# A two-layer graph attention network with a quantised FFN on one core: the FFN rebuilt, and the first edge layer's normalisation moved to ScalarE

## The chip, the cores and the metric

The kernel runs on one core of a Trainium2 chip. The metric is the device time of one execution in microseconds (us); lower is better. The core's engines work side by side and meet at semaphores: PE (TensorE, matrix products; PEld is its loading of weights), DVE (VectorE), ACT (ScalarE), POOL (GpSimd) and SP (SyncE, which here only issues DMAs). Each engine works off its own instructions in the order in which they are written. An instruction that waits therefore holds up everything behind it on its engine.

## What is computed

```python
# N = 10000 nodes of width D = 768, E = 5000 edges sorted by dst, H = 8 heads of HD = 96, L = 2 layers
def gatv2_layer(x, Ws, bs, Wd, bd, attn, src, dst):
    hs = (x @ Ws + bs).reshape(N, H, HD)
    hd = (x @ Wd + bd).reshape(N, H, HD)
    hs_e = hs[src]
    e = jax.nn.leaky_relu(hs_e + hd[dst], SLOPE)
    logits = jnp.einsum('ehd,hd->eh', e, attn)
    m = jax.ops.segment_max(logits, dst, num_segments=N)
    ex = jnp.exp(logits - m[dst])
    s = jax.ops.segment_sum(ex, dst, num_segments=N)
    alpha = ex / s[dst]
    out = jax.ops.segment_sum(alpha[..., None] * hs_e, dst, num_segments=N)
    return jax.nn.elu(out).reshape(N, DM)
...
h = _layernorm(x)
for l in range(L):
    h_new = gatv2_layer(h, Wsrc[l], bsrc[l], Wdst[l], bdst[l], attn[l], src, dst)
    h = layer_norm(h_new + h, ln_w[l], ln_b[l])
x = x + layer_norm(h, on_w, on_b)
...
x0 = _layernorm(x)                                # FFN, hidden width F = 48
xq = round(clip(x0 / mean(alpha_a1), -8, 7))
x1 = xq @ wq1.T * alpha_w1 * mean(alpha_a1) + b1
x1 = clip(gelu(x1), -10, 10)
hq = round(clip(x1 / mean(alpha_a2), -8, 7))
x = x + hq @ wq2.T * alpha_w2 * mean(alpha_a2) + b2
```

## The kernel before

Five stages follow one another, each ended by a barrier.

**Preparation** (lines 157 to 518) brings weights and edges into form. SP loads the FFN's small vectors, then fills the edge tables. DVE and ACT split the four 768x768 weight matrices into two half-precision parts each. The FFN's second weight is stored as three bf16 parts in w2p, 65 rows by 3 by 768: 48 rows of weights, zeros, and row 64 for the bias.

**Node stage** (lines 520 to 720): 40 blocks of 256 nodes (128 partitions, G = 2 nodes each). Most nodes have no incoming edge, so for every node the kernel computes what it would be without edges: a first layer norm, two more with weights, and a last one whose result is added to x. DVE makes the passes over the data (lines 621 to 656), ACT the sums and the squares (lines 697, 711), PE adds x and a bias into pX in PSUM (lines 600, 602). Each DVE iteration works on three blocks at once, two steps apart: the last norm of block i-6, the second of i-4, the first of i-2. The small instruction minus (line 667) turns the sums into means, and ACT's squares wait for it; DVE's var (line 645) waits for the squares. SP writes x_table and h_table, and stat_table with mean and 1/deviation of x for the first norm.

**Edge layers 0 and 1** (edge_layer): 40 tiles of 128 edges. POOL gathers the rows of source and target by indirect DMA (XS, XD), in layer 0 from x together with the rows of stat_table (SS, SD). In layer 0 DVE normalises both sides of tile t+2 in the function normalise (line 1238), as (row + SS[0]) * SS[1]. ACT (high, line 1156) and DVE (low, line 1232) split each row into two half-precision parts XH, SP transposes these by DMA (line 1031), PE multiplies them with the weights into pZ (line 1103, 72 matmuls a tile). ACT copies pZ to HS and ZC, DVE makes leaky relu, attention logits and the running maximum, ACT the exponential (line 1206). DVE multiplies HS with the softmax weights (line 1254), ACT copies it to half precision (VHI, line 1165), PE sums over the edges of a node into pA, ACT divides (GA, line 1200). The last row of GA goes by an SP DMA into row 0 of the next tile's HS (line 1036), since a node's edges may run on into the next tile. Then U (elu and residual, lines 1280, 1283), ACT's squares of U (lines 1170, 1173), the norm on DVE (lines 1330, 1334; in layer 1 also 1339, 1342), and POOL scatters U into h_table or x_table (line 1087). In layer 1 a gather with addition (line 1072) first adds x to U.

Each engine's body handles several tiles in one iteration i, as i.of(k) says: k = 1 is the next tile, k = -4 the one four back. The order inside a body is written by hand.

**FFN** (lines 737 to 925): 40 blocks of 256 nodes. DVE makes the statistics of the rows fX (lines 893 to 900), POOL the factor and offset (lines 799 to 805), ACT applies them (fY, line 856), DVE clips and rounds (lines 904, 907), PE transposes (line 821), ACT copies to fXT (line 864), PE makes the hidden product (line 829), ACT gelu (line 871), DVE four small instructions (lines 912 to 920), PE the output product with three parts of the weights (line 839), ACT copies it out of PSUM (fOC, line 878), POOL adds fX (line 795), and SP stores fX, the same buffer into which it was loaded.

The helper pipeline unrolls a body eight times in a hardware loop, with straight code ahead of it for (tail // 8 + 1) * 8 steps:

```python
def pipeline(eng, body, first, steps, lead, tail, unroll=UNROLL):
    lo = (tail // unroll + 1) * unroll
    hi = (steps - lead) // unroll * unroll
```

## Time and profile before

| | us |
|---|---|
| median of three runs | 2218.13 (2215.67 to 2222.96) |
| the profiled execution | 2223.58 |
| its span, first to last instruction | 2221.8 |
| DVE busy | 1916.2 (86%) |
| PE busy | 1724.9 (78%) |
| ACT busy | 1250.0 (56%) |
| POOL busy | 857.8 (39%) |

Busy times overlap, and each is a sum over stages with different limits. The spans of the stages are, from the span's start: preparation to 62 us, node stage to 590, edge layer 0 to 1220, edge layer 1 to 1916, FFN to the end. Rows of the trace give start, duration, engine and line; what stands in square brackets is the idle time of the engine before the row, and what ended it.

### The profile page before, as it was taken

How to read it: one execution, taken by the hardware profiler on the slowest of the kernel's cores; microseconds unless marked ns; L12 is line 12 of the kernel's file. 1: busy time of each engine (PE TensorE's matmuls, PEld its weight loads, DVE VectorE, ACT ScalarE, POOL GpSimd, SP SyncE). 2: the span in 40 equal slices, each digit the busy share in tenths (PEclk: the TensorE clock that was granted, in tenths of full speed). 3: DMA queues.
4: the chain of work that ended last, by engine and by line, in shares of the span. 5: the costliest groups of instructions: out<-in, count | busy, mean ns of one | idle time of the engine just before them, and what ended most of it. 6: DMA issues, size and time to landing. Idle time of an engine off the chain costs nothing. (4 is left out here: it accounts for less than half of the span.)

```text
span 2221.8 us, 31194 instructions
## 1 busy us (share of the span) xinstructions
PE 1724.9 (78%) x8259; PEld 847.5 (38%) x8259; DVE 1916.2 (86%) x3929; ACT 1250.0 (56%) x2962; POOL 857.8 (39%) x874
## 2 busy tenths in 40 slices
PE   0166666666599999999992799989999993189897
PEld 0011111111155555545551354445444551045453
DVE  6599999999569999999996389989899998399996
ACT  3566666665145555555553255655565564277775
POOL 0000000000264555555521224545445543388886
PEclk9998555555599999999996899999999996555655
DMA  5565656552375566656641767978888872446663
GB/s 185 194 200 187 199 188 196 190 189 115 114 163 110 127 137 134 136 124 139 139 98 50 176 104 136 157 131 154 141 157 150 156 141 59 145 185 227 229 233 121
DMA packets 341095, 339.67 MB, mean 153 GB/s; under 512 B 280039, under 2 KB 291216, under 8 KB 340962
## 3 DMA queue, kind: packets, MB, share of 16 engines
q1 hardware_dynamic: 309986, 228.56, 41.5%
q0 software_dynamic: 27520, 100.26, 18.5%
q10 hardware_dynamic: 3456, 9.44, 1.3%
q8 instruction: 40, 0.66, 0.1%
q14 instruction: 93, 0.76, 0.1%
HBM read 161.18 MB, written 123.78 MB: 128 GB/s over the span
## 5 line engine op out<-in xcount | busy, mean ns | idle before, releaser
L1103 PE MATMUL L_pZ<-W,L_hT 128*128 128x384 f16 x5760 | 1005.4, 330 | 0.0
L1103 PEld LDWEIGHTS L_pZ<-W,L_hT 128*128 128x128 f16 x5760 | 542.0, 99 | 397.2 <-issue 71.1
L602 PE MATMUL pX<-X,ident 128*128 128x384 f32 x320 | 260.0, 915 | 0.0
L600 PE MATMUL pX<-bias,pick 15*128 15x384 bf16 x160 | 78.1, 488 | 226.1 <-DVE Y L626 193.5
L1042 POOL MEMSET L_GA<- 1x768 f32 x2 | 1.5, 728 | 593.0 <-POOLq L121 593.0
L1200 ACT ACTIVATE L_GA<-L_pA,L_rs 128x96 f32<-128x96 f32 x720 | 167.8, 348 | 4.8 <-DVE L_rs L1293 4.3
L600 PEld LDWEIGHTS pX<-bias,pick 15*128 15x128 bf16 x160 | 15.7, 98 | 397.4 <-issue 249.6
L1099 PE MATMUL L_pZ<-bias,pick 15*128 15x384 bf16 x320 | 106.0, 331 | 62.7 <-DMA L_hT<-L_XH 62.7
L711 ACT ACTIVATE junk_sq<-Y,minus 128x768 bf16<-128x768 f32 x160 | 147.0, 920 | 6.8 <-DVE minus L667 6.8
L839 PE MATMUL fpO<-w2p,fHQ 65*128 65x384 bf16 x480 | 146.2, 487 | 2.0 <-ACT fOC L878 2.0
L711 ACT ACTIVATE junk_sq<-X,minus 128x768 bf16<-128x768 f32 x80 | 74.1, 927 | 129.9 <-DVE minus L667 129.9
L795 POOL TENSOR_TENSOR fX<-fOC,fX 128x1536 f32<-128x1536 f32 x40 | 137.4, 3435 | 18.8 <-ACT fOC L878 18.2
L1165 ACT ACTIVATE L_VHI<-L_HS 128x776 f16<-128x776 f32 x80 | 68.0, 850 | 131.9 <-DVE L_HS L1254 131.9
L1072 POOL DMA_INDIRECT L_U<-in_x_dram,L_idx_r x40 | 72.3, 1808 | 173.2 <-DVE L_U L1342 169.9
L1087 POOL DMA_INDIRECT h_table<-L_U,L_idx_o x40 | 47.3, 1183 | 212.3 <-DVE L_U L1334 212.3
L1187 ACT ACTIVATE L_vlog<-L_var 128x2 f32<-128x2 f32 x81 | 16.5, 203 | 198.4 <-DVE L_var L1287 198.4
L821 PE MATMUL fpT<-identb,fXQ 128*128 128x128 bf16 x480 | 55.0, 299 | 93.3 <-DVE fXQ L907 93.1
L1182 ACT ACTIVATE L_HS<-L_pZ 128x384 f32<-128x384 f32 x160 | 73.8, 477 | 84.5 <-PE L_pZ L1103 84.4
L893 DVE BATCH_NORM_STATS2 f_stats<-fX 128x6 f32<-128x384 f32 x160 | 77.6, 547 | 39.5 <-DMA fX<-x_table 30.2
L1121 PE MATMUL L_pA<-L_VHI,L_M 128*128 128x388 f16 x160 | 55.3, 346 | 60.0 <-DVE L_VLO L1268 60.0
L1156 ACT ACTIVATE L_XH<-L_XS 128x768 f16<-128x768 f32 x80 | 67.0, 838 | 61.2 <-DMA L_XS<-h_table,L_idx_s 24.2
L602 PEld LDWEIGHTS pX<-X,ident 128*128 128x128 f32 x320 | 79.1, 306 | 52.1 <-issue 52.1
(199 smaller groups left out, 3792.4 us busy)
## 6 DMA issues: line engine op xcount, KB each, us to landing
X<-in_x_dram SPq DMA_DIRECT2D x39, 768.0 KB, 6.6
h_table<-Y SPq DMA_DIRECT2D x39, 768.0 KB, 4.0
x_table<-Y SPq DMA_DIRECT2D x39, 768.0 KB, 4.7
fX<-x_table SPq DMA_DIRECT2D x39, 768.0 KB, 4.3
out_dram<-fX SPq DMA_DIRECT2D x39, 768.0 KB, 3.3
L_KR<-tile_rows SPq DMA_DIRECT2D x80, 64.0 KB, 3.2
L_hT<-L_XH SPq DMA_TRANSPOSE x320
stage<-in_L_gnn_Wsrc_dram ACTq DMA_DIRECT2D x12, 384.0 KB, 4.7
```

Of the source, the lines that this page charges most:

```text
L600: eng.matmul(pX[:, g, h, 0:HALF], pick[:, 2 * L, :], bias[:, h * HALF:(h + 1) * HALF], start=True, stop=False)
L602: op = eng.matmul(pX[:, g, h, 0:HALF], ident[:, :], X[c][:, g, h * HALF:(h + 1) * HALF], start=False, stop=True)
L711: op = eng.activation(junk_sq[:, 2 * level + g, :], rows_in[b.slot(8)][:, g, :], ACT.Square, bias=minus[:, q, level, g:g + 1], accum_out=s ...
L795: eng.tensor_tensor(xb[:, :, :], OC[b.slot(2)][:, :, :], xb[:, :, :], ALU.add).then_inc(s_fin, 1)
L839: op = eng.matmul(pO[:, g, h, 0:HALF], HQ[q][:, g * P:(g + 1) * P], w2p[:, part, h * HALF:(h + 1) * HALF], start=part == 0, stop=part == 2)
L893: op = eng.bn_stats(stats[:, q, g, h, :], X[c][:, g, h * HALF:(h + 1) * HALF])
L1072: eng.indirect_dma_start(U[c][:, :], None, x_in, bass.IndirectOffsetOnAxis(ap=idx_r[:, c:c + 1], axis=0), bounds_check=N - 1, oob_is_err=F ...
L1099: eng.matmul(pZ[:, h, 0:HALF], pick[:, 2 * layer + side, :], bias[:, h * HALF:(h + 1) * HALF], start=start, stop=False, skip_group_check=True)
L1103: op = eng.matmul(pZ[:, h, 0:HALF], hT[side][part][slot][:, c, :], W[side][wpart][:, c, h * HALF:(h + 1) * HALF], start=False, stop=c == K ...
L1165: eng.activation(VHI[t.slot(2)][:, :], HS[t.slot(4)][:, :], ACT.Copy).then_inc(s_vhi, 1)
L1182: eng.activation(HS[t.slot(4)][:, h * HALF:(h + 1) * HALF], pZ[:, h, 0:HALF], ACT.Copy, scale=Z_SCALE).then_inc(s_hscopy, 1)
L1200: op = eng.activation(GA[q][:, a:z], pA[:, bank, a - bank * VH:z - bank * VH], ACT.Copy, scale=rs[:, q, h:h + 1])
```

## The change

- The node stage also makes mean and deviation of each result row, as a fourth level of the means and squares, and writes ffn_table: offset and factor for the FFN's first norm, the factor already divided by the quantiser's step. The sum comes as an accumulator output of the instruction that makes the result. stat_table now holds offset (mean times factor) and factor instead of mean and factor.
- Edge layer 1 makes the same for the rows that it writes: ACT sums U after the gather with addition, squares it an iteration later, makes the pair so, and POOL scatters it into ffn_table.
- In edge layer 0 the gathered rows are normalised by ACT in one activation, with offset and factor as they stand in SS and SD.
- The FFN loads a block's factors with its rows (fS), has no statistics any more, applies them on ACT an iteration earlier, and DVE adds the output product from PSUM to fX, into four result buffers fO. POOL has no work in the FFN's loop. The hidden layer stands twice, in rows 0 to 47 and 64 to 111 of HQ, so that two of the three parts of the second weight (w2a) are multiplied in one matmul, with the bias rows 112 to 114; w2b is the third part. The four small DVE instructions become three.
- The tails are longer by one step in the node stage and by two in edge layer 1.

```diff
@@ node stage, vector
                                 y[:, g, :].rearrange("p (h d) -> p h d", h=2), rstd[:, p, 3 * G + g:3 * G + g + 1],
-                                pX[:, g, :, 0:HALF], ALU.mult, ALU.add)
+                                pX[:, g, :, 0:HALF], ALU.mult, ALU.add, accum_out=total[:, q, 3, g:g + 1])
...
+                    if (b := i.of(-6)).inside(NB):
+                        eng.wait_ge(s_x1, b.n + 1)
+                    if (b := i.of(-8)).inside(NB):
+                        eng.wait_ge(s_ffn, b.n + 1)
@@ node stage, scalar
-                    for level, b in ((0, i), (1, i.of(-2)), (2, i.of(-4))):
+                    for level, b in ((0, i), (1, i.of(-2)), (2, i.of(-4)), (3, i.of(-6))):
...
+                    if (b := i.of(-7)).inside(NB):
+                        eng.wait_ge(s_new, n + 5)
+                        wait(eng, s_fout[b.slot(2)], b.turn(2) * 16)
+                        op = eng.activation(ffn_stat[:, b.slot(2), :, 1], rstd[:, q, 4 * G:5 * G], ACT.Copy,
+                                            scale=step1[:, 1:2])
+                        op.then_inc(s_fr, 1)
+                        eng.wait_ge(s_fr, b.n + 1)
+                        for g in range(G):
+                            op = eng.activation(ffn_stat[:, b.slot(2), g, 0:1], minus[:, 1 - q, 3, g:g + 1], ACT.Copy,
+                                                scale=ffn_stat[:, b.slot(2), g, 1:2])
+                        op.then_inc(s_ffn, 1)
@@ FFN, tensor
-                                for part in range(3):
-                                    op = eng.matmul(pO[:, g, h, 0:HALF], HQ[q][:, g * P:(g + 1) * P],
-                                                    w2p[:, part, h * HALF:(h + 1) * HALF], start=part == 0,
-                                                    stop=part == 2)
+                                eng.matmul(pO[:, g, h, 0:HALF], HQ[q][0:FF + 3, g * P:(g + 1) * P],
+                                           w2a[:, h * HALF:(h + 1) * HALF], start=True, stop=False)
+                                op = eng.matmul(pO[:, g, h, 0:HALF], HQ[q][0:F, g * P:(g + 1) * P],
+                                                w2b[:, h * HALF:(h + 1) * HALF], start=False, stop=True)
@@ FFN, vector
+                    if (b := i.of(-5)).inside(NB):
+                        xb = X[b.slot(8)]
+                        eng.wait_ge(s_o, b.n + 1)
+                        wait(eng, s_out[b.slot(4)], b.turn(4) * 16)
                         for g in range(G):
+                            op = eng.tensor_tensor(O[b.slot(4)][:, g, :].rearrange("p (h d) -> p h d", h=2), pO[:, g, :, 0:HALF],
+                                                   xb[:, g, :].rearrange("p (h d) -> p h d", h=2), ALU.add)
+                        op.then_inc(s_fin, 1)
@@ edge_layer, gpsimd
+            if (t := i.of(-8)).inside(ET) and final:
+                c = t.slot(4)
+                wait_apart(eng, s_passed, (s_so, t.n + 1))
+                eng.indirect_dma_start(ffn_table, bass.IndirectOffsetOnAxis(ap=idx_o[:, c:c + 1], axis=0), so[:, c, :],
+                                       None, bounds_check=N - 1, oob_is_err=False).then_inc(s_soput[c], 16)
@@ edge_layer, scalar
+            eng.wait_ge(arrived, turn * 32 + 32)
+            eng.activation(data[:, :], data[:, :], ACT.Identity, bias=stat[:, 0:1], scale=stat[:, 1:2]).then_inc(
+                s_nrm[side], 1)
@@ edge_layer, vector
+                if final and roots_due(i):
+                    eng.wait_ge(s_sq, i.of(-4).n + 1)
...
+                if final and (b := i.of(-6)).inside(ET):
+                    eng.wait_ge(s_xsum, b.n + 1)
+                if final and (b := i.of(-8)).inside(ET):
+                    eng.wait_ge(s_so, b.n + 1)
```

ACT in edge layer 0, one iteration of the loop from ZC's first half to the conversion of XD; before:

```order
L1210 ACTIVATE L_ZC<-L_pZ 128x384
L1214 ACTIVATE L_EX<-L_GA 128x768
L1217 ACTIVATE L_ZC<-L_pZ 128x384
L1147 REGISTER_ALU
L1156 ACTIVATE L_XH<-L_XS 128x768
L1165 ACTIVATE L_VHI<-L_HS 128x776
L1170 ACTIVATE L_junk_sq,L_square<-L_U,L_minus 128x768
L1156 ACTIVATE L_XH<-L_XD 128x768
```

The same place now:

```order
L1248 ACTIVATE L_ZC<-L_pZ 128x384
L1252 ACTIVATE L_EX<-L_GA 128x768
L1176 ISA
L1177 ACTIVATE L_XS<-L_XS,L_SS 128x768
L1257 ACTIVATE L_ZC<-L_pZ 128x384
L1176 ISA
L1177 ACTIVATE L_XD<-L_XD,L_SD 128x768
L1159 REGISTER_ALU
L1168 ACTIVATE L_XH<-L_XS 128x768
L1187 ACTIVATE L_VHI<-L_HS 128x776
L1192 ACTIVATE L_junk_sq,L_square<-L_U,L_minus 128x768
L1168 ACTIVATE L_XH<-L_XD 128x768
```

The two normalisations (L1177) stand on either side of ZC's second half, ahead of the conversion of the next tile's XS.

ACT in edge layer 1, from VHI to the logarithm; before:

```order
L1165 ACTIVATE L_VHI<-L_HS 128x776
L1170 ACTIVATE L_junk_sq,L_square<-L_U,L_minus 128x768
L1173 ACTIVATE L_junk_sq,L_square<-L_U,L_minus 128x768
L1156 ACTIVATE L_XH<-L_XD 128x768
L1182 ACTIVATE L_HS<-L_pZ 128x384 x2
L1187 ACTIVATE L_vlog<-L_var 128x2
```

And now, on to the start of GA:

```order
L1187 ACTIVATE L_VHI<-L_HS 128x776
L1192 ACTIVATE L_junk_sq,L_square<-L_U,L_minus 128x768
L1195 ACTIVATE L_junk_sq,L_square<-L_U,L_minus 128x768
L1198 ACTIVATE L_junk_sq,L_square<-L_U,L_minus 128x768
L1206 ACTIVATE L_so<-L_rstd,step 128x1
L1208 ACTIVATE L_so<-L_minus,L_so 128x1
L1168 ACTIVATE L_XH<-L_XD 128x768
L1214 ISA
L1215 ACTIVATE L_HS<-L_pZ 128x384
L1214 REGISTER_ALU
L1215 ACTIVATE L_HS<-L_pZ 128x384
L1220 ACTIVATE L_vlog<-L_var 128x3
```

A third square (L1198) and the pair so (L1206, L1208) came in ahead of the conversion of XD; behind the exponential, before GA, stands the new sum (L1227).

DVE in the FFN's loop, one block; before:

```order
L893 BN_STATS f_stats<-fX 128x6 x4
L897 BN_AGGR f_mv<-f_stats 128x2 x2
L900 TENSOR_SCALAR f_var<-f_mv 128x2
L904 TENSOR_SCALAR fY<-fY 128x1536
L907 TENSOR_SCALAR fXQ<-fY 128x1536
L912 TENSOR_SCALAR fHG<-fHG 48x256
L914 TENSOR_SCALAR fHG<-fHG,step 48x256
L917 TENSOR_SCALAR fHG<-fHG 48x256
L920 TENSOR_SCALAR fHQ<-fHG 48x256
```

One block now:

```order
L897 TENSOR_TENSOR fO<-fpO,fX 128x768 x2
L903 TENSOR_SCALAR fY<-fY 128x1536
L906 TENSOR_SCALAR fXQ<-fY 128x1536
L912 TENSOR_SCALAR fHG<-fHG,step 112x256
L915 TENSOR_SCALAR fHG<-fHG 112x256
L918 TENSOR_SCALAR fHQ<-fHG 112x256
```

The statistics went, and the addition of the output product came to their place.

## Rows read from the trace of the kernel before

**Rows 1.** Windows by stage: stretch, us; busy us (count) by engine; PEclk; DMA share; GB/s

```profile
62.00:590.00 528.00, 318.86 (x480) 94.75 (x480) 484.67 (x916) 317.05 (x812) 0.00 (x0) 0.65 0.55 179
...
1220.00:1916.00 696.00, 582.89 (x3280) 306.93 (x3280) 581.88 (x1205) 366.52 (x962) 305.31 (x319) 0.92 0.74 136
1916.00:2222.00 306.00, 250.82 (x1200) 138.18 (x1200) 252.87 (x520) 210.95 (x281) 237.38 (x205) 0.56 0.54 201
```

**Rows 2.** Windows of steady stretches: edge layer 0, FFN (engines: PE, PEld, DVE, ACT, POOL)

```profile
1960.00:2187.00 227.00, 206.09 (x994) 113.34 (x993) 207.17 (x430) 173.22 (x233) 196.56 (x166) 0.58 0.60 220
...
650.00:820.00 170.00, 169.91 (x992) 91.81 (x991) 162.84 (x353) 98.58 (x260) 89.72 (x91) 1.00 0.59 124
```

**Rows 3.** Timeline of one block of the node stage

```profile
307.41 0.93 ACT L711 ACTIVATE junk_sq<-X,minus 128x768 bf16<-128x768 f32 x1 [3.48 <-DVE minus L667]
...
312.85 0.19 ACT L711 ACTIVATION_READ_ACCUMULATOR junk_sq<-Y,minus 128x1 f32 x1
...
315.43 0.16 DVE L645 TENSOR_SCALAR var<-square 128x2 f32<-128x2 f32 x1
...
319.42 0.17 DVE L667 TENSOR_SCALAR minus<-total 128x6 f32<-128x6 f32 x1
```

**Rows 4.** Groups by line (count | busy, mean ns | idle before), and timeline of layer 0

```profile
L1238 DVE TENSOR_SCALAR L_XS<-L_XS,L_SS 128x768 f32<-128x768 f32 x40 | 27.1, 679 | 8.3 <-DMA L_SS<-stat_table,L_idx_s 8.3
L856 ACT ACTIVATE fY<-fX,f_nm,f_r 128x768 f32<-128x768 f32 x80 | 77.8, 1021 | 27.6 <-POOL f_nm L805 27.3
...
906.20 0.49 ACT L1217 ACTIVATE L_ZC<-L_pZ 128x384 f32<-128x384 f32 x1 [0.96 <-PE L_pZ L1103]
```

**Rows 5.** Timeline of one tile of edge layer 1

```profile
1639.71 0.85 ACT L1165 ACTIVATE L_VHI<-L_HS 128x776 f16<-128x776 f32 x1 [1.91 <-DVE L_HS L1254]
...
1642.30 0.83 ACT L1156 ACTIVATE L_XH<-L_XD 128x768 f16<-128x768 f32 x1
...
1643.93 0.95 DVE L1232 SCALAR_TENSOR_TENSOR L_XH<-L_XD,L_XH 128x768 f16<-128x768 f32 x1
...
1646.87 0.20 ACT L1187 ACTIVATE L_vlog<-L_var 128x2 f32<-128x2 f32 x1 [2.99 <-DVE L_var L1287]
...
1649.33 0.54 SPq L1036 DMA_DIRECT2D L_HS<-L_GA  x1
...
1654.63 0.85 ACT L1165 ACTIVATE L_VHI<-L_HS 128x776 f16<-128x776 f32 x1 [2.43 <-DVE L_HS L1254]
```

**Rows 6.** DVE's waits, 1280 to 1860 us (total, times, longest); landing of L_HS

```profile
DVE L_HS L1254 <- DMA L_HS<-L_GA: 14.7, 8, 3.2
DVE L_HS L1247 <- issue: 7.4, 2, 4.4
...
DMA to landing us min/median/max: 1.7/3.1/7.4
```

**Rows 7.** Timeline, POOL at the end of edge layer 1

```profile
1909.00 1.04 POOL L1087 DMA_INDIRECT x_table<-L_U,L_idx_o  x1 [5.06 <-DMA L_U<-in_x_dram,L_idx_r]
```

**Rows 8.** Timeline, PE in the FFN, from one block's transposes to the next

```profile
2189.34 1.46 PE L821 MATMUL fpT<-identb,fXQ 128*128 128x128 bf16 x12 [0.37 <-DVE fXQ L907]
...
2192.13 4.02 PE L839 MATMUL fpO<-w2p,fHQ 65*128 65x384 bf16 x12
...
2195.95 1.49 PE L821 MATMUL fpT<-identb,fXQ 128*128 128x128 bf16 x12
```

**Rows 9.** DVE: groups by line, and f_var's durations (ns min/median/max, first and last start)

```profile
L626 DVE SCALAR_TENSOR_TENSOR Y<-Y,rstd,pX 128x768 f32<-128x768 f32 x80 | 77.3, 1008 | 7.7 <-PE pX L602 7.7
...
L904 DVE TENSOR_SCALAR fY<-fY 128x1536 f32<-128x1536 f32 x40 | 39.2, 979 | 4.7 <-ACT fY L856 4.7
L914 DVE TENSOR_SCALAR fHG<-fHG,step 48x256 f32<-48x256 f32 x40 | 13.8, 346 | 1.4
...
L900 DVE TENSOR_SCALAR f_var<-f_mv x40: 168/961/2214, 1926.1 to 2185.9; 128x2 f32<-128x2 f32 x40
```

**Rows 10.** Timeline, one of SP's small loads in the preparation

```profile
6.35 1.38 SPq L230 DMA_DIRECT2D aw<-in_L_ffn_alpha_w_dram  x1
```

294 lines of the change are left out of this document (146 added, 148 removed).

## The prediction

> **What bounds the kernel now.** I read the busy shares by stage first [rows 1]. The node stage, edge layer 1 and the FFN take 528, 696 and 306 us. In the node stage DVE is busy 92% of the time. In layer 1 both PE and DVE are at 84%, and in the FFN both at 82%. A busy share can't separate two engines that alternate, so I read steady stretches next [rows 2]. In edge layer 0 PE is busy for all of 170 us at the full clock, and its 992 matmuls at 82 a tile make 12.1 tiles of 14.1 us: PE bounds it, with DVE just behind. In the FFN the granted clock is 0.58, mostly its lower level of 1.2 GHz. PE is busy 206 of 227 us, and its 994 matmuls at 30 a block make 33.1 blocks, so 6.85 us a block. Then I read single cycles in order of time: a block of the node stage [rows 3], a tile of layer 0 [rows 4], a tile of layer 1 [rows 5, 6], and the FFN on PE and DVE [rows 8, 9]. In layer 1 DVE goes from one large instruction to the next in a tile of 14.9 us (VHI comes at 1639.71 in this tile, and at 1654.63 in the next), while PE needs the 14.1 us of layer 0.
>
> **Preparation.** SP gets two more small loads of the FFN's weights ahead of the edge tables. The same loads cost 1.38 us for the slower one now [rows 10], and DVE later waits for the edge tables. The bound is 0 to 2.8 us; I take 1.5, the slower one once, since the time of a repeated load is mostly issue. The four memsets, the second copy of w1T and the six placing DMAs lie beside the conversion of the weights.
>
> **Node stage, per block.** ACT gets two more squares (level 3) and the three small instructions of ffn_stat; stat takes one more. DVE gets no instruction, only an accumulated sum in two that exist. ACT's squares begin at 307.41, as soon as minus is there; DVE makes the next minus at 319.42, 12.1 us behind the one before. The read of the sixth square's sum begins at 312.85; DVE wants the squares at 315.43 [rows 3]. With half of that read, six squares take 5.5 us, 0.92 each; two more end at 314.9, and 0.5 us of cover is left. The small ones (0.19 us and less each) come behind the squares, where DVE doesn't wait until its next minus, 4 us later. So nothing in steady state; I take 1 us over the stage for the accumulator reads, with bounds 0 and 6.4 (80 reads of 0.08). SP now waits for ffn_stat ahead of the load of X, the write of x_table and the write of h_table. That load moves some 7 us back, but is issued two blocks, 24 us, ahead of its use. At the end one more step runs after the last block: two squares (1.84), the small chain on DVE and ACT, a DMA. I take 4 us. Node stage: +5.
>
> **Edge layer 0, per tile.** DVE loses both normalisations, 2 x 0.68 = 1.36 us; ACT gets them at the price of the same function with factor and offset from a tile, 1.02 us each [rows 4]. DVE isn't what PE waits for here, so the gain is covered by PE [rows 2]. The first one lands in the 0.96 us in which ACT waits for PE before ZC's second half [rows 4]. The second pushes the copy of XS to half precision back by 1 us, into the time in which ACT waits for DVE's product HS. At the start ACT must wait for both sides' statistics before it converts the first XS, and I add 1.5 us; where DVE comes late to PE after a jump of the loop, its new room gives back 0.5. Layer 0: +1, bounds -5 and +15 (0.4 us a tile if ACT is late for PE).
>
> **Edge layer 1, per tile.** This is the part against the change. ACT's sequence VHI, two squares, XH of XD runs beside five DVE instructions, and DVE then wants that XH [rows 5]. XH starts at 1642.30, would be done at 1643.13, and DVE takes it at 1643.93: 0.8 us of cover. The change puts a third square (0.92) and two dependent small instructions (of the kind of the logarithm, 0.20 us [rows 5]; the second starts when the first has ended and half overlaps with what follows, so 0.34) ahead of it. 1.26-0.78 = 0.48 us, and the cover is gone: DVE, which is the bound, waits that long. 38 tiles make 18 us. Queued behind it on ACT are the copies of HS, for which PE waits, but PE has 0.8 us of room in a tile. Next ACT gets the sum of the gathered rows, 0.83 us with its read, ahead of GA. It waits for the gather with addition, which lands about when ACT comes there. GA's row 127 goes by DMA into row 0 of the next HS. That DMA is issued at 1649.33. DVE's product HS uses it one instruction of 1 us ahead of VHI at 1654.63, so 4.3 us later, and its landing takes 1.7 to 7.4 us, 3.1 at the median [rows 6]. Eight times of 36 it is late already, 14.7 us in all. With 0.83 us less, eight late ones cost 6.6 us more and a few new ones are late; I take 8. GpSimd's extra scatter has room. At the end POOL alternates gather, 5 us of waiting, scatter [rows 7], and now a further small scatter; the statistics of the last tile come behind its gather. I take 4. The longer tail means straight code for 16 tiles instead of 8, so one jump back of the loop (3.7 us on DVE, of 7.4 in two [rows 6]) is gone: -3. Sum +27, bounds 0 (ACT catches up) and +60.
>
> **FFN, per block.** At half clock PE takes 2.79 us for transposes and hidden product and 3.82 for the output product of 12 matmuls [rows 8]. Eight instead of twelve take 2.55, so 5.34 in all. ACT loses the copy out of PSUM and is no bound. DVE loses the statistics, the wait inside f_var (0.96 us at the median for two numbers a partition, which take 0.17 at the least [rows 9]; POOL's long addition runs at the time) and one of the four clips. It takes on the addition from PSUM, for which the nearest row is the instruction that reads pX, 1.0 us each with 0.93 from one to the next, two a block. DVE: clip and rounding 2 x 0.95, the addition 2 x 0.95, three small ones of 0.35, together 4.8 us [rows 9]. The output product now waits for DVE's addition of the block before: it can start 0.2 us after the product ends and takes 1.9, which is over before PE has made the transposes and the hidden product, 2.8 us. So PE bounds at 5.34; I take 5.5 for handing over. 1.35 x 40 = 54 us, and 8 from filling and draining (no statistics before the first block, shorter last products, no POOL addition of 3.4 us behind each). FFN: -62, bounds -85 and -25.
>
> **Sum.** 1.5+5+1+27-62 = -27.5 us against the profiled execution's 2223.6, so 2196. The median of the runs is 2218.1, 0.25% lower; I give 2191 for it. A measurement of this kernel can tell about 0.3%, 7 us, from no change.
>
> **Rivals.**
> - *PE at full clock in the FFN.* PE then needs some 2.7 us, and DVE bounds at 4.8 to 4.9: 24 us less, 2167. For it: short stretches at 1.0 exist in the mean of 0.58. Against: PE was busy nine tenths of the time and yet stayed low [rows 2], and the change makes it no busier. The Trainium skill (TensorE: Matmul & The Clock Gate, Part 1) says that sustained activity releases the throttle. By that rule alone the FFN should run fast now and after; this trace does not agree, with 0.58. Chance 0.12.
> - *ACT's additions in layer 1 cost nothing*, since DVE is held elsewhere: 22 us less, 2169. Against it are the 0.78 us of cover that the rows show. Chance 0.13.
> - *The node stage's ring opens.* If squares end after DVE wants them (they have 0.5 us), each block gets up to 0.5 us: +20, 2211. Chance 0.07.
> - *The FFN's new ring or the DMAs bind at 6.2 us a block.* The same bytes in 5.5 us ask for 274 GB/s where 220 are moved at a share of 0.60 [rows 2], so 0.75 plus the small loads of factors: free, but not by much. +28: 2219, no change. Chance 0.10.
> - *Slower.* The row that goes from GA to the next HS is late in every tile of layer 1, because GA comes 0.83 us later and more DMAs share the queues. A late one waits 14.7/8 = 1.84 us; 32 more make +59: 2250. It decides from 0.7 us a tile on top of my 0.7. Chance 0.06.
>
> **How the numbers follow.** The forecast has 0.50, with 2180 to 2203 as its own range; 0.02 is left for the rest. Low end 2165 takes in the two faster rivals. High end 2213 takes in the node ring and part of the FFN's. Faster by over 0.3% (below 2211.5): forecast, both faster rivals and most of the node ring, and a little of it that slips: 0.83. Within 0.3%: 0.10. Slower: 0.07.
>
> **What would show it.** FFN blocks of 5.3 to 5.6 us with PE without pause at a clock near 0.5, and DVE idle before the addition from PSUM. In layer 1 an idle time of about 0.5 us on DVE before XH from XD, and more than eight waits for HS from GA; tiles of 15.4 us. Layer 0 at 14.1 to 14.2 us with DVE idle 1.3 us a tile. The node stage at 12.1 us a block with ACT's idle before the squares shrunk. I am wrong if layer 1 keeps 14.9 us, or if the FFN stays above 6 us.

## The result and the profile after

| | before | after |
|---|---|---|
| median of 4 runs, us | 2219.91 (2215.67 to 2222.96) | 2149.07 (2148.17 to 2158.48) |
| profiled execution, span | 2221.8 | 2147.7 |
| preparation, to SP's first load of the node stage | 61.1 | 59.7 |
| node stage | 528.6 | 534.3 |
| edge layer 0 | 628.0 | 619.8 |
| edge layer 1 | 700.8 | 726.0 |
| FFN, to the end | 303.2 | 207.8 |

The ratio is 0.9692, with a 95% interval of 0.9659 to 0.9724: 71 us faster where 28 were forecast. A stage is counted here from SP's first DMA of it to SP's first of the next. The differences, -1.4, +5.7, -8.2, +25.2 and -95.4, make the 74.1 us between the spans. The FFN moved furthest from its forecast. Its steady stretch, and then four windows of 10 us (columns as in [rows 1]):

```profile
1990.00:2120.00 130.00, 112.08 (x723) 62.99 (x722) 123.65 (x196) 106.24 (x141) 0.00 (x0) 0.89 0.94 332
2070.00:2080.00 10.00, 8.45 (x68) 4.96 (x65) 9.79 (x16) 8.37 (x12) 0.00 (x0) 1.00 0.98 346
2080.00:2090.00 10.00, 7.38 (x53) 4.11 (x53) 9.79 (x16) 8.51 (x12) 0.00 (x0) 1.00 0.96 317
2090.00:2100.00 10.00, 8.22 (x57) 4.35 (x56) 9.76 (x16) 8.49 (x12) 0.00 (x0) 1.00 1.01 375
2100.00:2110.00 10.00, 8.22 (x57) 4.33 (x56) 9.76 (x17) 7.87 (x11) 0.00 (x0) 1.00 1.01 360
```

26 matmuls a block make 27.8 blocks in 130 us, 4.67 us each, where [rows 2] gave 6.85. PE's clock is 0.89 where it was 0.58, and DVE, not PE, is busy nearly all the time. The same windows in the kernel before, around one that had the full clock:

```profile
2150.00:2160.00 10.00, 9.73 (x43) 5.15 (x42) 9.29 (x20) 8.37 (x12) 9.12 (x6) 0.52 0.61 213
2160.00:2170.00 10.00, 5.80 (x52) 3.68 (x50) 9.33 (x20) 7.29 (x11) 8.55 (x10) 0.99 0.73 278
2170.00:2180.00 10.00, 9.48 (x41) 4.97 (x40) 9.07 (x21) 8.45 (x11) 9.28 (x7) 0.50 0.21 84
```

At 0.99 PE was busy 5.8 of 10 us, since it could do no more blocks than the others let it, and the next window is at half clock. After the change it is busy 7.4 to 8.5 us at 1.00, and the full clock lasts through the four windows shown. It isn't unbroken: the mean of the stretch is 0.89. One block of the FFN after (timeline; start, duration; it answers to [rows 8]):

```profile
2054.20 0.96 DVE L906 TENSOR_SCALAR fXQ<-fY 128x1536 bf16<-128x1536 f32 x1
2055.70 0.84 PE L832 MATMUL fpT<-identb,fXQ 128*128 128x128 bf16 x12
2056.00 1.81 DVE L897 TENSOR_TENSOR fO<-fpO,fX 128x768 f32<-128x768 f32 x2
2056.38 0.82 PE L840 MATMUL fpH<-fXT,w1T 128*112 128x256 bf16 x6
2057.73 0.95 DVE L903 TENSOR_SCALAR fY<-fY 128x1536 f32<-128x1536 f32 x1
2057.96 0.32 PE L849 MATMUL fpO<-w2a,fHQ 115*128 115x384 bf16 x1 [0.76 <-DVE fO L897]
2058.80 0.96 DVE L906 TENSOR_SCALAR fXQ<-fY 128x1536 bf16<-128x1536 f32 x1
```

DVE's rounding comes every 4.60 us. From the start of the transposes to the end of the hidden product PE needs 1.50 us. In [rows 8] it needed 2.79 to the start of the output product. Then it waits for DVE's addition (0.76 us).

In edge layer 1 a tile takes 15.6 us, 14.9 before [rows 5]. The place where the forecast saw a loss (timeline; in brackets the idle time before):

```profile
1661.77 0.92 ACT L1198 ACTIVATE L_junk_sq<-L_U,L_minus 128x768 bf16<-128x768 f32 x1
1662.69 0.28 ACT L1206 ACTIVATE L_so<-L_rstd,step 128x1 f32<-128x1 f32 x1
1663.00 0.30 ACT L1208 ACTIVATE L_so<-L_minus,L_so 128x1 f32<-128x1 f32 x1
1663.20 0.83 ACT L1168 ACTIVATE L_XH<-L_XD 128x768 f16<-128x768 f32 x1
1664.06 0.96 DVE L1274 SCALAR_TENSOR_TENSOR L_XH<-L_XD,L_XH 128x768 f16<-128x768 f32 x1 [0.57 <-ACT L_XH L1168]
```

Third square, two small instructions, the copy of XD, and DVE idle for 0.57 us.

### The profile page after: what moved, and what is told of

The parts are those of the page before. It is cut to its first block and busy times, and to the rows that moved or that the text cites. A ratio compares the mean times of both kernels' runs of the same rounds, so it can differ in the third digit from the quotient of the medians.

```text
span 2147.7 us, 30932 instructions
## 1 busy us (share of the span) xinstructions
PE 1638.7 (76%) x8099; PEld 802.3 (37%) x8099; DVE 1801.7 (84%) x3665; ACT 1459.4 (68%) x3529; POOL 636.2 (30%) x715
## 5 line engine op out<-in xcount | busy, mean ns | idle before, releaser
L740 ACT ACTIVATE junk_sq<-Y,minus 128x768 bf16<-128x768 f32 x240 | 220.5, 920 | 6.5 <-DVE minus L692 6.5
L1220 ACT ACTIVATE L_vlog<-L_var 128x3 f32<-128x3 f32 (+1 forms) x83 | 16.9, 203 | 151.8 <-DVE L_var L1325 151.8
L740 ACT ACTIVATE junk_sq<-X,minus 128x768 bf16<-128x768 f32 x80 | 74.1, 927 | 61.8 <-DVE minus L692 61.8
L1274 DVE SCALAR_TENSOR_TENSOR L_XH<-L_XS,L_XH 128x768 f16<-128x768 f32 x80 | 76.1, 951 | 39.1 <-ACT L_XH L1168 39.0
L1091 POOL DMA_INDIRECT h_table<-L_U,L_idx_o x40 | 42.4, 1060 | 209.4 <-DVE L_U L1372 209.4
L867 ACT ACTIVATE fY<-fX,fS 128x768 f32<-128x768 f32 x80 | 77.9, 1021 | 30.1 <-DVE fXQ L906 25.4
L1274 DVE SCALAR_TENSOR_TENSOR L_XH<-L_XD,L_XH 128x768 f16<-128x768 f32 x80 | 76.2, 953 | 23.9 <-ACT L_XH L1168 23.8
L832 PE MATMUL fpT<-identb,fXQ 128*128 128x128 bf16 x480 | 40.7, 246 | 72.7 <-DVE fXQ L906 68.9
L1111 PEld LDWEIGHTS L_pZ<-bias,pick 15*128 15x128 bf16 x320 | 33.4, 104 | 160.2 <-issue 142.0
L1295 DVE SCALAR_TENSOR_TENSOR L_ZC<-L_ZC 128x768 f32<-128x768 f32 x80 | 76.1, 951 | 18.4 <-ACT L_ZC L1257 18.4
```

Of the source, the lines that this page charges most:

```text
L740: op = eng.activation(junk_sq[:, 2 * level + g, :], rows_in[b.slot(8)][:, g, :], ACT.Square, bias=minus[:, q, level, g:g + 1], accum_out=s ...
L867: op = eng.activation(Y[q][:, g, :], X[c][:, g, :], ACT.Identity, bias=FS[c][:, g, 0:1], scale=FS[c][:, g, 1:2])
L1111: eng.matmul(pZ[:, h, 0:HALF], pick[:, 2 * layer + side, :], bias[:, h * HALF:(h + 1) * HALF], start=start, stop=False, skip_group_check=True)
L1274: eng.scalar_tensor_tensor(XH[side][1][:, :], rows_in[:, :], H_SCALE, XH[side][0][:, :], ALU.mult, ALU.subtract).then_inc(s_lo[side], 1)
L1295: eng.scalar_tensor_tensor(z[:, :], z[:, :], SLOPE, z[:, :], ALU.mult, ALU.max).then_inc(s_lrelu, 1)
```

## What the runs showed of the FFN

All kernels of this section differ in the FFN alone. The experiments come first, and one table of them all at the end.

**PE's work.** First the kernel before with 8 output matmuls, then the changed kernel with 12:

```diff
-                                for part in range(3):
+                                for part in range(2):
...
-                                                    stop=part == 2)
+                                                    stop=part == 1)
```

> The kernel before with one edit in the FFN: 8 matmuls instead of 12 in the output product (the third, smallest part of the weights is left out), DVE, ACT, POOL and the DMAs unchanged. The theory of my prediction (PE bounds the block, at half clock): 4 x 0.32 = 1.27 us less a block, 6.85 to 5.6, FFN 303 to 253 us, kernel 2170. Rival: DVE's block alone is about 6.3 us (busy 9.1 of 10 us in the windows of the kernel before, and 9.3 in those at the full clock), so the block falls to 6.3 to 6.5 at the most, FFN 280 to 292, kernel 2197 to 2209, whatever the clock does.

Measured: 2211.2 us, ratio 0.9955 (0.9937 to 0.9973), FFN 293.5 us. The forecast's price for four matmuls fewer, 1.27 us a block or 51 us, comes out at 10. The clock stays low, and DVE is busy 91% of the time, POOL 89%:

```profile
1970.00:2180.00 210.00, 162.42 (x817) 90.64 (x815) 191.24 (x410) 165.67 (x223) 186.38 (x157) 0.59 0.61 225
```

```diff
-                                op = eng.matmul(pO[:, g, h, 0:HALF], HQ[q][0:F, g * P:(g + 1) * P],
-                                                w2b[:, h * HALF:(h + 1) * HALF], start=False, stop=True)
+                                for part in range(2):
+                                    op = eng.matmul(pO[:, g, h, 0:HALF], HQ[q][0:F, g * P:(g + 1) * P],
+                                                    w2b[:, h * HALF:(h + 1) * HALF], start=False, stop=part == 1)
```

> FFN only: the output product again has 12 matmuls of 384 columns a block instead of 8 (the third repeats the second, so the smallest term of the weights is added twice and the output is off by that little). DVE, ACT and the DMAs are as in the changed kernel. Theory A (PE's clock follows what the other engines let it do; DVE sets the pace): at the full clock 4 more matmuls are 4 x 0.16 = 0.64 to 1.1 us more for PE, which has about that much room in 4.6 us, so blocks stay at 4.6 to 5.0 us, the clock stays at 0.85 or above, FFN 208 to 225 us. Theory B (the amount of PE work held the clock low in the kernel before): the clock falls back to about 0.56, PE then needs 2.8+3.8 = 6.6 us a block, FFN 275 to 300 us, kernel 2220 to 2245.

Measured: 2166.46 us, ratio to before 0.9754 (0.9728 to 0.9779), FFN 229.0, a little above theory A's 208 to 225.

```profile
1960.00:2110.00 150.00, 137.87 (x876) 70.80 (x875) 131.46 (x207) 113.68 (x146) 0.00 (x0) 0.90 0.92 305
```

The clock stays at 0.90. So the number of matmuls had not held the clock down; at this clock the four cost 21 us.

**DVE's work.** The changed kernel with DVE's statistics put back (unused), then also with 12 matmuls:

```diff
+                    if (b := i.of(-1)).inside(NB):
+                        eng.wait_ge(s_y, b.n + 1)
+                        for g in range(G):
+                            for h in range(2):
+                                eng.bn_stats(stats[:, b.slot(2), g, h, :], X[b.slot(8)][:, g, h * HALF:(h + 1) * HALF])
```

> The changed kernel, and DVE computes four unused statistics of X in each block of the FFN, as it did before. PE, ACT and the DMAs as in the changed kernel. In the kernel before PE was busy only 5.8 of 10 us in the windows at the full clock, and the next windows were at half; in the changed kernel it is busy 8.2 of 10 at the full clock, which lasts. Theory A (the lighter DVE lets PE keep busy and so keep the full clock): with statistics DVE needs 4.5 + 4 x 0.45 = 6.2 to 6.4 us a block, PE at the full clock is busy 3.7 of it, and the clock falls to 0.5 to 0.65; FFN 265 to 285 us. Theory B (the clock is high since PE's own stream has changed: fewer, fuller products): the clock stays at 0.85 or above, with the same time, DVE's. The time tells nothing here, the granted clock does.

> The two edits together, PE's output product with 12 matmuls (the smallest term added twice) and DVE's four unused statistics: what PE and DVE did before, but with the accumulator added by DVE and nothing on POOL. Theory A: clock 0.5 to 0.6, PE needs 6.6 us a block at half clock, DVE 6.3: FFN 290 to 305 us as before, so that DVE and PE alone explain the old time. Theory B: clock 0.85 or more, FFN 265 to 280, and the old time needs POOL or the wait for two numbers besides.

Windows of the first and, under it, of the second:

```profile
1970.00:2180.00 210.00, 182.85 (x858) 99.30 (x856) 205.29 (x362) 125.06 (x165) 0.00 (x0) 0.63 0.70 237
```

```profile
1970.00:2200.00 230.00, 218.93 (x1016) 102.75 (x1015) 212.29 (x371) 130.62 (x169) 0.00 (x0) 0.60 0.66 221
```

Theory A held for both. DVE is busy 98% of the time in the first and sets 6.36 us a block (858/26 in 210 us), and the clock is back at 0.63 although PE does exactly what it does in the changed kernel: FFN 274.9, time 2213.11. With 12 matmuls DVE is no longer the bound: PE is busy 95% at 0.60, FFN 293.8, and the one run took 2235.75 us. One edit on DVE alone takes back 67 of the 95 us.

The mirror of it: the kernel before, with DVE's statistics over 8 columns.

```diff
-                                op = eng.bn_stats(stats[:, q, g, h, :], X[c][:, g, h * HALF:(h + 1) * HALF])
+                                op = eng.bn_stats(stats[:, q, g, h, :], X[c][:, g, h * HALF:h * HALF + 8])
```

> The kernel before, where DVE's four statistics of a block in the FFN go over 8 columns each instead of 384 (the output differs for it): DVE loses 4 x 0.4 = 1.6 us of its 6.2 us a block, PE's 12 output matmuls, ACT, POOL and the DMAs are unchanged. Theory A (DVE held the block, and PE's low clock followed from it): the block falls to what POOL's long addition and its waits allow, 5.6 to 6.1 us, the clock rises above 0.75, FFN 250 to 270 us, kernel 2170 to 2187. Theory of my prediction (PE at half clock bounds the block and its clock is not DVE's affair): 6.6 to 6.8 us a block, clock below 0.6, FFN 296 to 303, kernel 2213 to 2220.

Measured: 2214.93 us, ratio 0.9988 (0.9972 to 1.0003), FFN 295.6. Theory A as I had written it fell here, and the rows say why. DVE's f_var (durations min/median/max in ns), in this run:

```profile
L900 DVE TENSOR_SCALAR f_var<-f_mv x40: 169/2517/3061, 1922.4 to 2174.9; 128x2 f32<-128x2 f32 x40
```

and its timeline:

```profile
2051.37 0.37 DVE L893 BATCH_NORM_STATS2 f_stats<-fX 128x6 f32<-128x8 f32 x4 [0.22 <-DVE fHQ L920]
2051.75 3.43 POOL L795 TENSOR_TENSOR fX<-fOC,fX 128x1536 f32<-128x1536 f32 x1 [0.45 <-ACT fOC L878]
2052.21 3.00 DVE L900 TENSOR_SCALAR f_var<-f_mv 128x2 f32<-128x2 f32 x1
2055.41 1.69 POOL L799 TENSOR_TENSOR f_r<-f_var,f_power 128x2 f32<-128x2 f32 x1 [0.23 <-DVE f_var L900]
```

The statistics are 1.6 us shorter, and f_var, two numbers a partition, takes 2.5 us at the median where it took 0.96 [rows 9]. It ends at 2055.21, just behind the end of POOL's addition at 2055.18. DVE's "busy" time here is waiting. The Trainium skill (SBUF — State Buffer, "Who interferes with whom") says that GpSimd and VectorE have one pair of SBUF ports in common and that the holder locks the other out until its instruction ends; this trace agrees, and by the forecast's own row it should have been read so. In the kernel before POOL itself hardly stops (groups by line, 1960 to 2180 us; idle before, by what ended it):

```profile
L795 POOL TENSOR_TENSOR fX<-fOC,fX 128x1536 f32<-128x1536 f32 x33 | 113.4, 3438 | 5.5 <-ACT fOC L878 4.9 <-issue 0.4
L799 POOL TENSOR_TENSOR f_r<-f_var,f_power 128x2 f32<-128x2 f32 x32 | 54.1, 1691 | 7.6 <-DVE f_var L900 7.6
L801 POOL TENSOR_SCALAR f_r<-f_r,step 128x2 f32<-128x2 f32 x32 | 13.1, 410 | 6.6 <-POOL f_r L799 6.6
L805 POOL TENSOR_SCALAR f_nm<-f_nm 128x2 f32<-128x2 f32 x32 | 6.9, 214 | 6.9 <-POOL f_nm L803 6.9
```

With L803, another 0.21 us, 3.44 + 1.69 + 0.41 + 0.21 + 0.21 is 5.96 us a block. The waits are hand-overs of about 0.2 us each, and they bring it to 6.7 or 6.8, the period of a block. f_var waits for the addition, and the next small ones wait for f_var.

**POOL's addition** over 8 columns, in the kernel before, alone and with the short statistics:

```diff
-                        eng.tensor_tensor(xb[:, :, :], OC[b.slot(2)][:, :, :], xb[:, :, :], ALU.add).then_inc(s_fin, 1)
+                        eng.tensor_tensor(xb[:, :, 0:8], OC[b.slot(2)][:, :, 0:8], xb[:, :, 0:8], ALU.add).then_inc(s_fin, 1)
```

> The kernel before, where POOL's addition of a block in the FFN (3.43 us over 1536 columns) goes over 8 columns of each row (the output lacks the sum elsewhere). PE, ACT, DVE and the DMAs unchanged. Theory C (POOL's own chain closes at 3.43 + 0.23 + 1.69 + 0.2 + 0.41 + 0.21 + 0.4 + 0.2 = 6.7 to 6.9 us a block and DVE's f_var is held while the addition runs): POOL falls to about 3.6 us, f_var to its least, 0.17 us, and DVE from 6.2 to some 5.3 us; the block is then PE's 6.6 us at half clock, as in the run with 12 matmuls and statistics in the changed kernel: FFN 285 to 295, kernel 2202 to 2212. If PE then finds the full clock, the block is DVE's, 5.3 to 5.5, FFN 240 to 255. Rival (POOL's addition hides beside the rest and nothing is held): FFN 300 to 303, kernel 2220, and f_var stays near 1 us.

> The kernel before with both: POOL's addition over 8 columns and DVE's four statistics over 8 columns each (the output differs for both). PE keeps its 12 output matmuls. Theory C: with POOL at 3.6 us and DVE at 3.7 us a block, neither holds PE, which can be busy all the time at the full clock: the block is 4.9 to 5.2 us as in the changed kernel with 12 matmuls, clock above 0.8, FFN 220 to 240 us, kernel 2140 to 2160. Rival (my prediction's view, the half clock is PE's own state whatever the others do): 6.6 us a block, clock 0.5 to 0.6, FFN 285 to 300, kernel above 2200.

f_var falls to its least in both, which shows the hold. In the first:

```profile
L900 DVE TENSOR_SCALAR f_var<-f_mv x40: 168/168/171, 1923.8 to 2180.1; 128x2 f32<-128x2 f32 x40
```

But the time hardly moves: 2209.75 us and FFN 288.5 alone (0.9957, 0.9936 to 0.9979), as theory C had it. With both it is 2209.62 and 296.3 (0.9957, 0.9938 to 0.9976), where theory C said 220 to 240 for the FFN. In the second POOL is busy 76 and DVE 105 of 200 us, and the longest wait of DVE is a new one:

```profile
DVE f_stats L893 <- DMA fX<-x_table: 77.0, 24, 4.4
```

SP's timeline in that run:

```profile
2052.17 0.34 SPq L770 DMA_DIRECT2D fX<-x_table  x1
2052.77 0.35 SPq L774 DMA_DIRECT2D out_dram<-fX  x1
2059.64 0.34 SPq L770 DMA_DIRECT2D fX<-x_table  x1
2060.18 0.35 SPq L774 DMA_DIRECT2D out_dram<-fX  x1
```

In the kernel before a result is written back over X and stored from there, and the load of a block waits until the store of the block eight earlier has landed. That is the store which SP issued just before. With both queued a load comes 6.9 us behind the last store, and DVE has no data. In the kernel before SP waited 101.5 us for the stores and 81.6 us for POOL, by turns (total, times, longest wait, in a steady stretch):

```profile
SPq L770 <- DMA out_dram<-fX: 101.5, 31, 5.1
SPq L774 <- POOL fX L795: 81.6, 32, 3.6
```

**The result buffers.** First the changed kernel with this one part undone, then the kernel before with this one part alone, then that with both cuts. Below is the diff of the first; the other two do the reverse, with POOL's sum going to O. The edit has two sides that were not separated: where the result goes, and whether X is loaded two or three blocks ahead:

```diff
-                    if (b := i.of(3)).inside(NB):
-                        wait(eng, s_fin, b.n - 7)
+                    if (b := i.of(2)).inside(NB):
+                        wait(eng, s_out[c], b.turn(8) * 16)
...
-                        eng.dma_start(node_rows(out, b), O[b.slot(4)][0:parts(b), :, :].rearrange(
-                            "p g d -> p (g d)")).then_inc(s_out[b.slot(4)], 16)
...
+                        eng.dma_start(node_rows(out, b), X[b.slot(8)][0:parts(b), :, :].rearrange(
+                            "p g d -> p (g d)")).then_inc(s_out[b.slot(8)], 16)
...
-                        wait(eng, s_out[b.slot(4)], b.turn(4) * 16)
...
-                            op = eng.tensor_tensor(O[b.slot(4)][:, g, :].rearrange("p (h d) -> p h d", h=2), pO[:, g, :, 0:HALF],
+                            op = eng.tensor_tensor(xb[:, g, :].rearrange("p (h d) -> p h d", h=2), pO[:, g, :, 0:HALF],
```

> The changed kernel with one part of the FFN undone: DVE writes the sum back over X, SP writes the output from X, and a load of X waits for the output write of the block that had its buffer, as before. That write is the one that SP issued just ahead of it, so SP's loads and writes go in turn: 6.9 us from write to load with both queued (the run with POOL's addition and the statistics shortened), 3.4 us with the write alone. Theory (this ring is a bound of its own, behind the others in the kernel before): 6.6 to 7.4 us a block again, DVE idle until X has come, PE's clock back at 0.55 to 0.7, FFN 275 to 300, kernel 2215 to 2240. Rival (the result buffers only tidy; the old bounds were POOL and DVE): FFN 205 to 220, kernel 2150 to 2160.

> The kernel before, with own result buffers in the FFN and loads three blocks ahead, as in the changed kernel, and nothing else: POOL adds into the result buffer, DVE computes its statistics, PE has 12 output matmuls. Theory (POOL's chain of 6.7 us, PE's 6.6 at half clock and DVE's 6.2 all still hold the block): no gain, FFN 293 to 303, kernel 2211 to 2221. Rival (the ring alone held the block): FFN 260 or less.

> The kernel before with the result buffers of the run before, and POOL's addition and DVE's statistics over 8 columns each (the output differs for both). PE keeps its 12 output matmuls. Without the result buffers the same two cuts gave FFN 296 us with DVE idle 3.2 us a block for the load of X. Theory (all three had to go for PE to be kept busy, and its clock follows): blocks of 4.9 to 5.3 us as in the changed kernel with 12 matmuls, clock above 0.8, FFN 225 to 245, kernel 2145 to 2165. Rival (the half clock is PE's own in this kernel): 6.6 us a block, clock 0.5 to 0.6, FFN 280 to 295, kernel 2200 to 2213.

The first: 2212.31 us, ratio 0.9964 (0.9945 to 0.9982), and FFN 279.7 in the profiled execution, which at 2220.38 us was the longest of ten. Its waits of SP, and of ACT for the factors that are loaded behind X:

```profile
SPq L803 <- DMA out_dram<-fX: 167.3, 31, 7.2
```

```profile
ACT fY L866 <- DMA fS<-ffn_table: 93.3, 30, 4.4
```

DVE is busy only 147.61 of 220 us there and the clock is 0.59. The second gained nothing, as foreseen: 1.0002 (0.9985 to 1.0018), FFN 302.3. With POOL's addition, the statistics and the store out of the way PE's clock rises, though PE's work is that of the kernel before: FFN 250.8, 2165.97 us, ratio 0.9754 (0.9718 to 0.979).

```profile
1970.00:2120.00 150.00, 127.80 (x821) 77.98 (x819) 104.94 (x352) 138.95 (x192) 78.34 (x135) 0.79 0.89 283
```

The block is 5.5 us rather than the 4.9 to 5.3 of the theory, and ACT is busy 93%: it still copies the product out of PSUM, 1.5 us a block, which the change took away too. By that share ACT is the next bound; no run took this copy away by itself.

**What is left.** The changed kernel without its clip:

```diff
-                        eng.tensor_scalar(Y[q][:, :, :], Y[q][:, :, :], QN, QP, ALU.max, ALU.min).then_inc(s_clip, 1)
-                        eng.wait_ge(s_clip, b.n + 1)
+                        pass
```

> The changed kernel without DVE's first clip of the normalised rows in the FFN (that clip is left out, the rounding stays; the output differs where it would have cut). DVE loses 0.95 us a block. In the changed kernel DVE is busy 9.5 of 10 us, PE 8.2 to 8.9 and the DMAs' share is 0.94 to 1.0. Theory: DVE bounds the block at 4.5, and the block falls to 3.9 to 4.1 (PE at the full clock is next), FFN 188 us, kernel 2130. Rival: the DMAs are as full as DVE, the block stays at 4.3 to 4.5 us, FFN 200 to 208, kernel 2143 to 2149.

Measured: 2131.17 us, FFN 192.9.

```profile
1960.00:2110.00 150.00, 129.24 (x925) 71.24 (x925) 128.82 (x215) 135.41 (x175) 0.00 (x0) 1.00 0.95 353
```

0.95 us off DVE gives 0.45 a block (4.22 from 4.67), between the two theories' 3.9 to 4.1 and 4.3 to 4.5. DVE was the bound, and ACT at 90% and the DMAs at 0.95 stand right behind. This was the only run of the FFN with a mean clock of 1.00 over a whole steady stretch.

| FFN | us | block, us | clock | what holds it |
|---|---|---|---|---|
| before | 303.2 | 6.85 | 0.58 | POOL 6.8, PE 6.6 at half clock, stores and loads in turn, DVE 6.2 |
| before, 8 matmuls | 293.5 | 6.68 | 0.59 | POOL |
| before, short statistics | 295.6 | 6.80 | 0.61 | POOL |
| before, short addition | 288.5 | 6.79 | 0.65 | PE, DMA |
| before, both short | 296.3 | 7.11 | 0.61 | stores and loads in turn |
| before, result buffers | 302.3 | 6.82 | 0.64 | POOL |
| before, all three | 250.8 | 5.48 | 0.79 | ACT |
| after, result buffers undone | 279.7 | 6.79 | 0.59 | stores and loads in turn |
| after, statistics and 12 matmuls | 293.8 | 6.79 | 0.60 | PE at half clock |
| after, statistics | 274.9 | 6.36 | 0.63 | DVE |
| after, 12 matmuls | 229.0 | 5.14 | 0.90 | PE at the full clock |
| after | 207.8 | 4.67 | 0.89 | DVE |
| after, no clip | 192.9 | 4.22 | 1.00 | ACT, DMA |

Blocks are the matmuls of a steady stretch, by 26, or 30 with 12 in the output product. The last column is read from each run's windows and waits, not tested for every run. With the addition alone shortened, the block is only 0.06 us shorter in the steady stretch, 2.4 us over 40 blocks, so the rest of its 15 us would lie in filling and draining.

## What the runs showed of the edge layers

**Edge layer 1, the copy of XD.** ACT makes it ahead of its squares, first in the changed kernel, then in the kernel before:

```diff
+            if final and (t := i.of(1)).inside(ET):
+                high(1, t)
             if roots_due(i):
...
-            if (t := i.of(1)).inside(ET):
+            if not final and (t := i.of(1)).inside(ET):
                 high(1, t)
```

> Edge layer 1 only: ACT copies XD to half precision ahead of the three squares of VHI instead of behind them. DVE waits 62.8 us for that copy in 42 tiles of the changed kernel (0.57 us in the tile at 1664). Theory: that wait is on the way of a tile, layer 1 falls from 726 by some 20 us to 704 to 710, and DVE's idle time before XH from XD is near 0; kernel 2129. Rival: DVE's wait only moves to ACT's squares, which now end 0.9 us later (DVE or PE waits for them or for HS), layer 1 stays at 720 to 726.

> The kernel before, with the one edit that gained 18 us on the changed kernel: in edge layer 1 ACT copies XD to half precision ahead of its squares. Theory: the gain was the undoing of a wait that only the third square had opened, and the kernel before had 0.8 us of cover there: layer 1 stays at 698 to 701, kernel 2216 to 2222. Rival: that order is better in any case, layer 1 falls by 10 us or more, kernel 2209 or less, and then not all of the 18 us belong to the change.

The first is the fastest kernel that computes everything: 2129.72 us, ratio to before 0.9578 (0.9553 to 0.9603), layer 1 at 708.4. The second gains nothing: 0.9991 (0.9973 to 1.0009), 700.3. So the gain is the undoing of a wait that the change had opened. DVE's waits for that copy in the changed kernel:

```profile
DVE L_XH L1274 <- ACT L_XH L1168: 37.4, 34, 12.6
```

and in the first run:

```profile
DVE L_XH L1276 <- ACT L_XH L1168: 18.9, 3, 12.2
DVE L_HS L1292 <- DMA L_HS<-L_GA: 19.3, 16, 2.6
```

Three waits, at the layer's start, are in every kernel. The 31 others, 18.5 us, are gone, and a tile takes 14.8 to 15.0 us. The kernels with the same layer 1 as the changed one had 719.2 to 726.0 us, 722.8 in the mean of seven. Against that mean the copy is worth 14 us. The medians of the whole kernel, 2149.07 and 2129.72, put it at 19, so 14 to 19 us is what can be said.

**The third square** over 8 columns:

```diff
-                    op = eng.activation(junk_sq[:, 2, :], U[t.slot(4)][:, :], ACT.Square, bias=minus[:, p, 2:3],
+                    op = eng.activation(junk_sq[:, 2, 0:8], U[t.slot(4)][:, 0:8], ACT.Square, bias=minus[:, p, 2:3],
```

> The changed kernel, where ACT's third square of a tile in edge layer 1 goes over 8 columns instead of 768 (the output differs for it): all waits and instructions stay, and ACT is 0.75 us shorter ahead of the copy of XD. Theory (DVE's wait for XH of XD costs the time): layer 1 falls by as much as with the copy moved ahead, 726 to 705 to 709 us, kernel 2129. If it falls further, to 700 as in the kernel before, ACT's load itself costs the rest; if it stays above 715, the copy's move gained by something else.

Measured: 2114.85 us, layer 1 at 691.9, so 31 us less, twice the copy's share. Besides DVE's wait for XD it takes away most late rows from GA (DVE waits 3.0 us for three). The square's whole price is larger than the stall that it causes at one place. The longer ACT sequence shows elsewhere too: from 1220 us on DVE waits 7.1 us for the third square ahead of L1325, where it waited 3.1 for the second one before. The parts were not tried one by one.

**The sum of the gathered rows**, over 8 columns, and then whole but at the end of ACT's sequence, with the copy of XD ahead:

```diff
-                eng.activation(junk_sum[:, :], U[t.slot(4)][:, :], ACT.Copy, accum_out=total[:, q, 2:3]).then_inc(
+                eng.activation(junk_sum[:, 0:8], U[t.slot(4)][:, 0:8], ACT.Copy, accum_out=total[:, q, 2:3]).then_inc(
```

> The changed kernel, where ACT's sum of the gathered rows in edge layer 1 goes over 8 columns (the output differs for it): the wait for the gather stays, and GA comes 0.75 us earlier. The theory of my prediction (the sum makes GA and with it the row carried to the next HS late): 8 us less, layer 1 at 716 to 719, DVE's wait for that row below 8 us in all; kernel 2141. Rival (the sum is covered, since ACT waits there for PE and DVE anyway): layer 1 stays within 3 us of 723, kernel 2146 to 2149.

> Edge layer 1 only: the copy of XD ahead of the squares as in the run before, and also ACT's sum of the gathered rows at the end of its sequence, behind the copies for the next tile, instead of ahead of GA. Theory: the sum, 0.8 us ahead of GA, makes the carried row late (DVE waits 13.9 us for it in 12 tiles) and GA late; with both moved layer 1 loses 25 us, back to 700, kernel 2124. Rival: the sum's place is covered and only the copy matters: no gain beyond the run before. Against both: the sum's late end holds back the gather's buffer, layer 1 grows.

The first: 2143.0 us, layer 1 at 719.7. DVE's waits for the carried row, in the changed kernel and then in this run:

```profile
DVE L_HS L1290 <- DMA L_HS<-L_GA: 12.5, 11, 2.2
```

```profile
DVE L_HS L1290 <- DMA L_HS<-L_GA: 5.9, 6, 2.0
```

The stage is 3 us below the mean and within the spread of 7. The waits are 6.6 us shorter, and the median of the kernel is 6 us lower, with intervals of the ratio that just overlap (0.9625 to 0.9674 against 0.9659 to 0.9724). So the sum costs 0 to 6 us here, which these runs can't narrow. The second: 2141.59 us, layer 1 at 716.4, 8 us worse than with the copy alone. DVE's multiplication of the sums then waits for it, 21.8 us in nine tiles. The sum stood well where it was.

**Edge layer 0.** DVE normalises again:

```diff
-                normalise(0, t)
...
-                normalise(1, t)
...
+                        eng.tensor_scalar(data[:, :], data[:, :], stat[:, 1:2], stat[:, 0:1], ALU.mult, ALU.add).then_inc(
+                            s_nrm[side], 1)
```

> Edge layer 0 alone goes back: DVE normalises the gathered rows XS and XD itself, from the factor and offset in the table, and ACT does it no more; all else is as in the changed kernel. Layer 0 went from 628 to 620 us with the change, 14.21 to 14.01 us a tile. Theory: these 8 us are DVE's lighter load, since DVE and PE wait for each other in turn and DVE's two passes of 0.68 us lay partly on the way: layer 0 comes back to 626 to 629 us and the kernel to 2156. Rival: the 8 us are from something else that the change moved (the tables' order, DMA load, PE's clock): layer 0 stays at 619 to 621, kernel 2149. Second rival, my forecast: ACT's passes cost it something at the start, so that taking them off ACT gains 1 us.

Measured: 2149.95 us, the same as the changed kernel's 2149.07, layer 0 at 622.3. The first theory fell: giving the passes to ACT is worth 2 us. A tile is 0.2 us shorter by it, and the first one starts 3 us later. Yet layer 0 had 628 to 630 us in the kernel before and the seven built from it. From the start of DVE's VLO in one tile to the next, the two jumps back of the loop cost 17.0 and 17.4 us before, 15.2 and 15.2 in this run, at 14.2 otherwise: 4 of the 6 us. Which of the small edits there does it (DVE's sum of y and its wait are gone in layer 0, and ACT starts a step earlier) was not tried and stays open.

## Why the prediction missed

The direction was right, and so were the signs of the node stage, layer 1 and the FFN; preparation and layer 0 came out below nothing where a little was added. The size was off by 43 us in the medians and by 47 between the profiled spans, 33 of the 47 in the FFN.

- **Preparation**, +1.5 forecast, -1.4 measured. The preparation took 59.7 to 61.7 us over the kernels, so nothing is told there.
- **Node stage**, +5: +5.7. DVE's steps stay at 12.1 to 12.2 us where nothing disturbs them. They are 1.4 us longer in all, and the one more step at the end takes 3.2. The accumulator reads and the squares' cover were priced about right.
- **Layer 0**, +1: -8.2. The start costs 3 us (1.5 forecast), but a tile takes 14.0 us instead of 14.2, and the jumps cost less. "PE bounds" was too simple: PE was busy all the time in a steady stretch, but not at the jumps (it waits 2.70 us for DVE's VLO at 840.81, before the change).
- **Layer 1**, +27: +25.2, by means +25. The stall on the copy of XD is 0.57 us where 0.48 were forecast, 18.5 us over the layer where 18 stood; the two small instructions take 0.51 us, not 0.34. The 8 us more for the carried row didn't come on balance: DVE waits for it 12.5 us in 11 tiles, 14.7 in 8 before. The run with the short sum has 5.9, so the sum does make the row late, by 6.6 us, while something else gives it time; that it is the longer tile is an argument, not shown. (The carried row is GA's row 0 in the code, not its row 127.) The square's load costs beyond its stall, which fills the place of this term: the total is near by luck in part.
- **FFN**, -62: -95.4. This is the step that failed: "So PE bounds at 5.34", with PE kept at half clock. It took PE, busy nine tenths at a low clock, for the cause. The runs show that PE followed. Fewer matmuls alone gave 10 us of the 51 forecast for them. Three circles of waits each paced the block at 6.2 to 7.1 us: POOL's chain with its hold on DVE's f_var, the stores and loads in turn, and DVE's work with the statistics. The low clock made PE's 6.6 us a fourth. With the rest gone PE went to the full clock, and DVE bounds at 4.5 to 4.7 us, where I had 4.8 for its instructions.

The rival with the full clock had the right mechanism and got 0.12. What I set against it, that the change makes PE no busier, confused a busy share at half clock with one at the full: 206 of 227 us at 0.58 are, as an estimate, the work of 53% at the full clock (0.91 x 0.58), and the window at 0.99 shows 5.8 of 10 us. Its 2167 was still high by 18 us, layer 0 and a shorter block. The rival in which ACT's additions cost nothing took off 22 us, while the sum's terms for them are 18 and 8, so 26. On the rule that activity releases the throttle (the Trainium skill, TensorE: Matmul & The Clock Gate, Part 1), the prediction said that the trace disagrees. With less in PE's way the runs agree with it: 0.89 after the change, 1.00 over the steady stretch without the clip. They do not settle why PE stayed at 0.50 in windows where it was busy 9.6 to 10 of 10 us (10.00 from 2130 to 2140 us, before the change).

## What to carry to other kernels

When an engine looks like the bound at a low clock, ask how busy it would be at the full clock. If that is well short of all the time, look for what paces it, and price the stage at the full clock once that is gone. Before pricing one edit, add up each circle of waits of the stage by itself, engine by engine and load by store. Four stood at 6.2 to 7.1 us here, so five single or paired cuts gave 1 to 15 us, and the change, which removes them all, 95. A tiny instruction whose duration varies widely, as f_var's from 0.17 to 3.06 us, may be a wait. Shortening the statistics ahead of it only lengthened it here.

## What I had not expected of the hardware

POOL's addition of 1536 columns holds an unrelated DVE instruction to its end: 0.96, 2.5 and 0.17 us for the same f_var, with normal statistics, short ones and a short addition. DVE's BATCH_NORM_STATS2 ran beside the same addition at its usual 0.54 us, so not every DVE instruction is held. The DMAs moved 353 GB/s at a share of 0.95 in the FFN without the clip. With a load behind each store, and POOL and DVE both shortened, they moved 211 at 0.68 while DVE waited for rows.
